# Transposes of context and probabilities by SBUF-to-SBUF transfers, output products in f16, and a new order

## The diff under test

The context's and the probabilities' transposes leave TensorE. ScalarE and VectorE (for the context ScalarE and GpSimd) first write high and low f16 parts in SBUF, and a transposing transfer on SyncE's queue writes them transposed into SBUF: one of 128 x 768 for each sequence's context, two of 128 x 1024 for its probabilities. The products with `wo`, `wff` and `wproj`, in f32 before, are three f16 products each, with new high and low parts of both sides; ScalarE and GpSimd make those of the activations. The retention stages get two further banks, those that the transposes used. The loads of `qkvff`, `W1` and `W2` move to ScalarE's queue; warming products of TensorE at the start are 24 and then groups of four between the first stages; the stages' order is new on all engines.

```diff
+            def transpose_context(t, b):
+                n, par = 4 * t + b, b % 2
+                sp.wait_ge(sem("hi_done"), n + 1)
+                sp.wait_ge(sem("lo_done"), n + 1)
+                need(sp, sem("v_done"), n - 1)
+                need(sp, sem("ct_in"), 16 * n)
+                sp.dma_start_transpose(c_t[:, par, :, :, :].rearrange("p j k n -> p (j k) n"),
+                                       c_16[:, par, :, :].rearrange("p j n -> p (j n)")
+                                       ).then_inc(sem("ct_in"), 16)
+
+            def transpose_probs(t, b, pair):
+                n, par = 4 * t + b, b % 2
+                sp.wait_ge(sem(f"p_lo{pair}_ready"), n + 1)
+                need(sp, sem("pv_done"), 2 * n - 3 + pair)
+                need(sp, sem(f"pt_in{pair}"), 16 * n)
+                sp.dma_start_transpose(p_t[:, par, pair, :, :, :].rearrange("p x k n -> p (x k) n"),
+                                       p_16[:, par, pair, :, :].rearrange("p x n -> p (x n)")
+                                       ).then_inc(sem(f"pt_in{pair}"), 16)
...
-            def context_transposed(t, b):
...
             def keys(t, b):
                 n, par = 4 * t + b, b % 2
-                pe.wait_ge(sem("ct_ready"), n + 1)
+                pe.wait_ge(sem("ct_in"), 16 * (n + 1))
...
-            def probs_transposed(t, b, pair):
...
-                pe.wait_ge(sem(f"p_hi{pair}_ready"), n + 1)
-                pe.wait_ge(sem(f"p_lo{pair}_ready"), n + 1)
+                pe.wait_ge(sem(f"pt_in{pair}"), 16 * (n + 1))
...
             def WO(u):
...
                 for h in range(2):
-                    last = mm(bank(u, "WO")[:, 0:C], o_t[:, h, :, :], wo[:, h, :], start=(h == 0), stop=(h == 1))
+                    o = bank(u, "WO")[:, 0:C]
+                    mm(o, o_hi[:, h, :, :], wo_hi[:, h, :], start=(h == 0), stop=False)
+                    mm(o, o_hi[:, h, :, :], wo_lo[:, h, :], start=False, stop=False)
+                    last = mm(o, o_lo[:, h, :, :], wo_hi[:, h, :], start=False, stop=(h == 1))
...
                 for e in range(4):
-                    mm(bank(u, "ACC")[:, 0:C], ff_g[:, e, :], wff[:, e, :], start=(e == 0), stop=False)
+                    o = bank(u, "ACC")[:, 0:C]
+                    mm(o, ff_hi[:, e, :], wff_hi[:, e, :], start=(e == 0), stop=False)
+                    mm(o, ff_hi[:, e, :], wff_lo[:, e, :], start=False, stop=False)
+                    mm(o, ff_lo[:, e, :], wff_hi[:, e, :], start=False, stop=False)
...
-            def context_taken(t, b):
...
             def probs_high(t, b, pair):
-                n = 4 * t + b
-                act.wait_ge(sem("pt_done"), 2 * n + 1 + pair)
-                need(act, sem("pv_done"), 2 * n - 1 + pair)
-                copy(p_hi[:, pair, :, :], p_pt[:, :].rearrange("p (j n) -> p j n", j=4), P_UP
-                     ).then_inc(sem(f"p_hi{pair}_ready"), 1)
+                n, par = 4 * t + b, b % 2
+                act.wait_ge(sem("exp_done"), 4 * n + 2 * pair + 2)
+                need(act, sem(f"pt_in{pair}"), 16 * (n - 1))
+                copy(p_16[:, par, pair, 0, :].rearrange("p (i n) -> p i n", i=2), prob[:, par, 2 * pair:2 * pair + 2, 0:MF],
+                     P_UP).then_inc(sem(f"p_hi{pair}_ready"), 1)
...
-                low_part(p_lo[:, pair, :, :], p_pt[:, :].rearrange("p (j n) -> p j n", j=4),
-                         p_hi[:, pair, :, :], P_UP).then_inc(sem(f"p_lo{pair}_ready"), 1)
+                need(dve, sem(f"pt_in{pair}"), 16 * (n - 1))
+                low_part(p_16[:, par, pair, 1, :].rearrange("p (i n) -> p i n", i=2), prob[:, par, 2 * pair:2 * pair + 2, 0:MF],
+                         p_16[:, par, pair, 0, :].rearrange("p (i n) -> p i n", i=2), P_UP
+                         ).then_inc(sem(f"p_lo{pair}_ready"), 1)
...
-        SHARED = {"OT": r1, "WO": r1, "TR": r0, "QK": r1, "GA": r0, "FFN": r0, "VR": r1, "T2": r1, "Y": r0, "ACC": r0,
-                  "YT": r1, "T3": r1, "Ha": r1, "Hb": r0, "O2": r1, "ST0": r0, "ST1": r1}
...
+        r2, r3 = p_ct, p_pt
+        SHARED = {"OT": r0, "WO": r0, "TR": r0, "GA": r0, "FFN": r0, "ST0": r0, "Y": r0,
+                  "QK": r1, "VR": r1, "T2": r1, "ST1": r1, "YT": r1,
+                  "T3": r2, "Ha": r2, "O2": r2, "ACC": r3, "Hb": r3}
```

More of the change, by code:

```diff
@@ L457, in step @@
                 run(load_context, t + 1, 1)
-                run(load_mask, t, 2)
-                run(load_xq, t + 2)
+                run(load_mask, t, 3)
+                run(store, t - 19)
+                run(load_context, t + 1, 2)
+                run(transpose_probs, t, 0, 0)
+                run(load_xr, t - 1)
+                run(transpose_probs, t, 0, 1)
+                run(transpose_probs, t, 1, 0)
+                run(transpose_context, t + 1, 0)
+                run(load_xq, t + 3)
@@ L460, in step @@
+                run(transpose_probs, t, 1, 1)
                 run(load_context, t + 1, 3)
[L461 to L465, removed]
+                run(transpose_context, t + 1, 1)
+                run(transpose_probs, t, 2, 0)
+            for t in range(-3, T + 19):
                 step(t)
@@ L492, in wait_busy @@
                 keep_busy(8)
-            def context_transposed(t, b):
[L495 to L505, removed]
             def keys(t, b):
                 n, par = 4 * t + b, b % 2
-                pe.wait_ge(sem("ct_ready"), n + 1)
+                pe.wait_ge(sem("ct_in"), 16 * (n + 1))
                 if n == 0:
-                    pe.wait_ge(sem("wkv_split"), 2)
+                    pe.wait_ge(sem("wk_in"), 66)
                 need(pe, sem("v_lo_ready"), n)
@@ L967, in _ @@
[L967 to L973 removed]
+                (XT, 0): [(keep_warm, 1)],
+                (Q, 0): [(keep_warm, 2)],
@@ L974, in _ @@
+                (Hb, 5): [(FFN, 7)],
+                (ACC, 6): [(wait_busy, 3), (YT, 7)],
+                (O2, 5): [(ACCff, 7), (ACC, 7)],
+                (T3, 6): [(wait_busy, 4)],
+                (Hb, 6): [(wait_busy, 5)],
+                (T3, 7): [(wait_busy, 6)],
+                (Ha, 7): [(O2, 6)],
             }
-            run = runner(moved, [])
+            run = runner(moved, [(keys, 0, 0)])
             def step(t):
                 run(scores, t, 0, 0)
+                run(YT, t - 3)
+                run(keys, t, 1)
@@ new lines, in step @@
+                run(scores, t, 2, 0)
+                run(attend, t - 1, 3, 1)
+                run(VR, t - 2)
+                run(scores, t, 2, 1)
+                run(T2, t - 2)
+                run(keys, t, 3)
+                run(FFN, t - 2)
+                run(scores, t, 2, 2)
+                run(values, t, 3)
+                run(O2, t - 4)
+                run(scores, t, 2, 3)
+                run(attend, t, 0, 0)
+                run(attend, t, 0, 1)
+                run(scores, t, 3, 0)
@@ L1029, in step @@
[L1029 removed]
                 run(values, t + 1, 0)
[L1031 to L1036 removed]
+                run(OT, t - 1)
+            for t in range(-1, T + 4):
                 step(t)
@@ new lines, in step @@
+                run(probs_high, t, 2, 1)
+                run(y_squares, t - 2)
+                run(exps, t, 3, 0)
+                run(context_high, t + 1, 2)
+                run(exps, t, 3, 1)
+                run(keys_high, t + 1, 0)
+                run(exps, t, 3, 2)
+                run(exps, t, 3, 3)
+                run(OT, t - 1)
+                run(probs_high, t, 3, 0)
+                run(probs_high, t, 3, 1)
+                run(values_high, t + 1, 0)
+                run(context_high, t + 1, 3)
@@ L1346, in _ @@
+                run(keys_high, t + 1, 1)
+                run(y_high, t - 2)
+                run(squares_sum, t - 1)
+                run(Ha, t - 3)
+                run(values_high, t + 1, 1)
+                run(Hb, t - 3)
             for t in range(-1, T + 3):
@@ L1812, in step @@
-                run(y_variance, t - 3)
+                run(ACC, t - 3)
+                run(ffn_norm, t - 3)
+                run(keys_low, t, 2)
+                run(mask_scores, t, 1, 2)
+                run(GA, t - 2)
+                run(mask_scores, t, 1, 3)
+                run(q_norm, t + 2)
+                run(T2, t - 2)
+                run(output_taken, t - 1, 3)
+                run(values_low, t, 2)
+                run(mask_scores, t, 2, 0)
+                run(gate_out, t - 2)
                 run(probs_low, t, 0, 0)
-                run(mask_scores, t, 1, 2)
@@ L1844, in step @@
                 run(mask_scores, t, 3, 3)
+                run(y_variance, t - 2)
+                run(Q, t + 1)
                 run(probs_low, t, 2, 1)
+                run(probs_low, t, 2, 0)
+                run(y_norm, t - 2)
+                run(keys_low, t + 1, 0)
+                run(output_taken, t, 1)
                 run(values_low, t + 1, 0)
-                run(T2, t - 2)
-            for t in range(-2, T + 3):
+            for t in range(-2, T + 4):
                 step(t)
@@ new lines, in step @@
```

(24 more changed lines are left out.)

1300 lines of the change are left out of this document (720 added, 580 removed).

## The computation

```python
# cross attention, 16 heads of 16; context is (32, 257, 192)
q, k, v = norm(x) @ Wq, context @ Wk, context @ Wv
attn = softmax(q @ k.T * 16 ** -0.5 + mask)
x = x + (attn @ v) @ Wo
# retention: w_qkvff gives q, k, v and ff
h = norm(x)
y = (xpos(q) @ xpos(k).T * decay) @ v
y = silu(h @ w_gated.T + b_gated) * groupnorm(y)
x = h + x + gelu(ff) @ w_ff.T + y @ w_proj.T + b_proj
# feed-forward
x = x + gelu(norm(x) @ ternary(W1).T + b1) @ ternary(W2).T + b2
```

## Baseline

| what | before |
|---|---|
| time, median of 3 (range) | 372.88 us (372.37 to 373.0) |
| profiled execution, its time | 373.25 us |
| its span | 370.4 us |
| TensorE (PE) busy | 339.8 us, 92% |
| weight loads (PEld) busy | 270.2 us, 73% |
| VectorE (DVE) busy | 288.0 us, 78% |
| ScalarE (ACT) busy | 247.9 us, 67% |
| GpSimd (POOL) busy | 236.3 us, 64% |
| TensorE on the chain that ended last | 61% |
| DMA, bytes moved | 20.32 MB |

### Its profile

One profiled execution on the slowest core, in us unless ns is written; L12 is line 12 of the kernel. 1 busy time (PEld: TensorE's weight loads), 2 busy tenths in 40 slices (PEclk: granted clock), 3 DMA queues, 4 the chain that ended last, 5 costly groups with the idle time before them and its releaser, 6 DMA issues.

```text
span 370.4 us, 11920 instructions
## 1 busy us (share of the span) xinstructions
PE 339.8 (92%) x4240; PEld 270.2 (73%) x4240; DVE 288.0 (78%) x857; ACT 247.9 (67%) x636; POOL 236.3 (64%) x393
## 2 busy tenths in 40 slices
PE   7787768999999999999999999999999998889785
PEld 5565456887778787887787887887877886577564
DVE  1357688899988988788888887898789788856643
ACT  1369667897988875977688768866975793251322
POOL 2240758465378567876688859866786576684480
PEclk9589699999999999999999999999999999999999
DMA  6583265752110210030012112000010001000000
GB/s 192 154 287 86 64 124 159 147 93 85 33 37 16 76 50 10 16 81 24 25 36 59 41 35 80 7 19 3 9 44 18 3 2 31 2 0 18 0 2 29
DMA packets 33337, 20.32 MB, mean 55 GB/s; under 512 B 12704, under 2 KB 32384, under 8 KB 33280
## 3 DMA queue, kind: packets, MB, share of 16 engines
q1 hardware_dynamic: 32832, 19.18, 19.6%
q10 hardware_dynamic: 448, 0.39, 0.4%
HBM read 18.47 MB, written 1.10 MB: 53 GB/s over the span
## 4 chain that ended last, share of the span: by engine, by line
PE 61%; POOL 15%; DVE 10%; issue 6%; ACT 3%; DMA 2%; SPq 1%; DVEq 0%; POOLq 0%; ACTq 0%
PE p_pt L559 6%; PE p_s L544 4%; PE p_r L781 2%; PE p_ct L504 2%; PE p_r L637 2%; PE p_r L587 2%; PE p_o L576 2%; PE p_s L546 2%; PE p_s L545 2%; PE p_kv L528 2%; PE p_kv L516 2%; PE p_r L606 2%; POOL c L1868 1%; POOL w_t L1936 1%; PE p_o L578 1%
## 5 line engine op out<-in xcount | busy, mean ns | idle before, releaser
L1077 ACT ACTIVATE prob_raw<-sm,neg_max 128x257 f32<-128x257 f32 x128 | 64.5, 505 | 3.6 <-DVE neg_max L1379 3.4
L1379 DVE CUSTOM_DVE_ANT_0 sm<-p_s,mask_b 128x257 f32<-128x257 f32 x128 | 51.8, 419 | 10.8 <-PE p_s L546 8.3
L1356 DVE SCALAR_TENSOR_TENSOR p_lo<-p_pt,p_hi 128x512 f16<-128x512 f32 x64 | 43.9, 686 | 5.0 <-ACT p_hi L1043 4.8
L1043 ACT ACTIVATE p_hi<-p_pt 128x512 f16<-128x512 f32 x64 | 37.9, 592 | 14.1 <-PE p_pt L559 13.9
L559 PE MATMUL p_pt<-ident,prob_raw 128*128 128x128 f32 x256 | 40.0, 279 | 2.4 <-DVE p_lo L1356 1.9
L1868 POOL TENSOR_TENSOR c<-ctx_s,c 128x384 f16<-128x384 f32 x32 | 29.8, 930 | 17.1 <-ACT c L1043 17.0
L559 PEld LDWEIGHTS p_pt<-ident,prob_raw 128*128 128x128 f32 x256 | 27.8, 141 | 6.3 <-issue 3.9
L1401 DVE COPY o_raw<-p_o 32x64 f32<-32x64 f32 x128 | 27.4, 214 | 5.2 <-PE p_o L578 2.1
L576 PE MATMUL p_o<-v_s,p_hi 128*128 128x64 f16 x256 | 29.2, 194 | 1.3 <-DVE p_lo L1356 1.3
L1043 ACT ACTIVATE c_t<-p_ct 128x768 f16<-128x768 f16 x32 | 25.8, 805 | 5.9 <-PE p_ct L504 5.8
L578 PE MATMUL p_o<-v_s,p_lo 128*128 128x64 f16 x256 | 29.1, 194 | 0.0
(11 more groups left out here) (304 smaller groups left out, 1200.1 us busy)
## 6 DMA issues: line engine op xcount, KB each, us to landing
ctx_s<-in_ctx SPq DMA_DIRECT2D x32, 192.0 KB, 2.6
mask_b<-mask_dram SPq DMA_DIRECT2D x32, 64.2 KB, 3.1
w_n<-in_w SPq DMA_DIRECT2D x2, 1024.0 KB, 8.4
qkvff_n<-in_qkvff SPq DMA_DIRECT2D x1, 1280.0 KB, 6.8
xq<-in_x SPq DMA_DIRECT2D x8, 128.0 KB, 2.0
xr<-in_x SPq DMA_DIRECT2D x8, 128.0 KB, 2.7
out<-qkvff_n SPq DMA_DIRECT2D x8, 128.0 KB, 2.5
vl<-vl_dram SPq DMA_DIRECT2D x4, 224.0 KB, 6.1
```

The lines of the kernel that those rows point to most:

```text
L1043: return nc.scalar.activation(o, i, ACT.Copy, scale=scale)
L1077: nc.scalar.activation(prob[:, par, g, :], sm[:, g, :], ACT.Exp, bias=neg_max[:, g:g + 1], scale=-1.0, accum_out=sums[:, b, g:g + 1]).then ...
L1356: return v.scalar_tensor_tensor(out=o, in0=x, scalar=scale, in1=high, op0=ALU.mult, op1=ALU.subtract)
L1379: v.tensor_tensor_reduce(sm[:, g, :], p_s[half][:, 0:M], mask_b[:, b, :], -(HD ** -0.5), HUGE, ALU.add, ALU.min, neg_max[:, g:g + 1]).then ...
```

## Expected

The prediction took TensorE's order and amount of work to bound 60 to 300 us, with VectorE as the floor after the change. 372.9 less 25 in the middle and 7 at the ends gave about 341 us, between 323 and 364.

## Timing with the edit

The kernel now needs 4.0% more time.

The changed kernel is slower: 387.33 us (median of four runs, 386.01 to 391.24) against 372.94 us, a ratio of 1.040 with a 95% interval of 1.032 to 1.048. The forecast was 341 us. The profiled execution took 388.23 us with a span of 386.4 us (before: 370.4).

A forecast was written before the change was run, and what follows sets the result against it.

The forecast's parts named there:

- TensorE bounds the middle, and the change relieves it: From 60 to 300 us, TensorE's order and amount of work bind; its need falls from 238.0 to about 192 us.
- The output products in three f16 products cost less than in f32: Retention's feed-forward product: twelve f16 instructions take about 1.5 us a block against 1.94; with two smaller products, perhaps 1 saved.
- VectorE keeps its work: From 60 to 300 us, low parts are only read from SBUF instead of PSUM; VectorE's 206.6 us set the floor.
- The middle 25 us shorter: The stretch from 60 to 300 us takes about 215 us, 25 less, as two dependent engines don't both reach the floor.
- The ends 7 us shorter, from four retention banks: At the ends, with TensorE busy 56.6 of the last 71 us, four banks and earlier stages save 7 us.
- The rival, transfers one after another on one queue, about 386 us: Transposing transfers share one queue: 3.5 us per 256 KB, 38 us a block, about 386 us; slower given 0.18.

## Looking back

### Why the prediction was wrong

**The main cause.** The change took 26.1 us of work off TensorE (339.8 to 313.7 us busy) and got nothing for it in the middle, because VectorE, with GpSimd close behind, became the limit: it was busy for 186.5 of the 200 us from 100 to 300 us (171.2 before; its low parts of the probabilities alone rose from 43.9 to 57.0 us over the run), and the pace stayed at 8.66 us a sequence (8.70 before). With three quarters of VectorE's low part of the probabilities left out the same kernel took 375.5 us in place of 387.3. And the start, whose order was rewritten, lost 17.6 us by the fifth sequence (its keys at 79.6 us, before at 62.0), which the middle, at the old pace, never made up. The first finding explains why the kernel is not faster, the second why it is slower. The first is shown by the shortened low part; of the second the place is shown, and its cause only in part (below). With the front of the start put back and three quarters of the low part left out it took 370.3 us, a little less than the 372.9 of the kernel before.

**TensorE bounds the middle, and the change relieves it: right, with a size off.** From 60 to 300 us TensorE's work was to fall from 238.0 to about 192 us; it fell to 211.7. That stretch of the new kernel holds part of its late start, though; from 100 to 300 us it fell from 198.8 to 179.4. So the term was about twice too large. One part of that is read from the traces: the 384 score products of the attention kept TensorE busy for 41.2 us before and 52.0 after, while in the new order two of them follow within 0.15 us of each other less often (28 times in place of 48, counted on the first of each three), and the warming products took 18.2 us in place of 14.0. The rest is not settled; the end did not hang on it.

**The output products in three f16 products cost less than in f32: right.** The twelve f16 products that replace the feed-forward's eight f32 ones start in one block between 206.1 and 207.3 us, 1.5 us with the last one's length, as forecast, against 1.94 us.

**"VectorE keeps its work": the step that failed.** The forecast took reading the probabilities from SBUF in place of PSUM for a change of address. It changed the price. The low part took 686 ns with one operand in PSUM (671 to 693) and takes 905 on average with both in SBUF (678 to 2,378), 57.0 us in place of 43.9 over the run. The address itself cost nothing: the 12 low parts that met almost no GpSimd work took 686 ns as before. The price is the wait for GpSimd: all 30 low parts of more than 720 ns end 0.54 to 0.55 us after the end of a GpSimd operation that ran as they began. The longest one shows it: where GpSimd works for 2.42 us on a tile in SBUF from 170.24 us, the low part that begins at 170.83 takes 2.38. The keys' low part, the same instruction with its first operand still in PSUM, kept its 675 to 696 ns. With the new high and low parts of the activations on GpSimd and ScalarE, GpSimd is also busier (171.9 of 200 us; 147.6 before), so there is more to meet. The Trainium skill, "SBUF — State Buffer", section "SBUF: two separate sides", has a rule by which an instruction of VectorE with two inputs in SBUF and one of GpSimd that reads SBUF exclude each other for their whole length; this case's trace agrees in the pair just told. That the wait is what the low part pays is read from the trace; no run took GpSimd's work away from it or put the operand back into PSUM.

**The middle 25 us shorter: wrong**, by that step. The floor was taken as VectorE's old 206.6 us with some loss on top; VectorE's work itself rose, and the middle gained nothing. By an estimate from the windows, 240 us of the middle now hold 224 us of VectorE's work (186.5 of 200) in place of 206.6, and VectorE was busy for 93% of the time where the forecast had 96 (206.6 of 215): about 18 of the missing 25 us are the added work, the other 7 the lower share. Over the run the low parts of the probabilities are 13.1 of the 17.0 us that VectorE's work rose.

**The ends 7 us shorter, from four retention banks: wrong.** The forecast looked at the end and not at the start, though the diff gave all engines a new order. The end, from the last exponential to the last instruction, went from 54.9 to 59.6 us (370.4 - 315.5; 386.4 - 326.8). The start lost 17.6 us. What was read in the trace: the first query is loaded behind twelve small vector loads, SyncE's queue stands 13.5 us at a transfer whose data isn't ready, the fourth context's transfer is issued behind that and the projections' weights, and TensorE waits 9.1 us for sums that ScalarE now forms later. What was shown: with the front of the start put back the kernel took 383.7 us, 3.6 less and near the noise, though the first scores came at 23.8 us in place of 29.7; taking the fifth context ahead of the ternary stage as well gave the fifth keys at 65.2 us but 383.0 us in all, since the sixth came only 1 us earlier; cutting the ternary stage's work to almost nothing gave 2 us at the ninth sequence, and the kernel before with the same cut stayed at 372.5. **Open** is thus what holds back the last 8 us of the start, after these repairs. Three things are in question. The first is SyncE's in-order queue: with the projections' weights moved ahead of the fourth context's transfer, that transfer was issued 5.0 us later and the kernel took 7.7 us longer, so it can hold the start; but in the change as made it does not hold much of it, since with all 96 transposing transfers left out, and so nothing waiting on the queue for the probabilities, the fifth keys still came at 78.3 us (79.6). The second is the chains of waits across the five engines. The third, which neither the forecast nor an experiment weighed, is TensorE's granted clock: from 60 to 80 us it was 0.68 of the full one (1.00 before), after 10 us in which TensorE was busy for 1.48. The chain that ended last spends 11.2 us there on TensorE at the lower level, 1.2 GHz, and by an estimate the upper one would have made that up to 5.6 us shorter.

**The rival, transfers one after another on one queue, about 386 us: the right number by the wrong way.** The kernel took 387.3 us, but with all 96 transposing transfers left out it took 386.9, at the same pace. One of 128 x 1024 landed in 3.3 us, close to the 3.5 estimated; sixty-four of those and thirty-two of the context's overlapped with the work. Where the queue was seen to matter is the order in which it was told to issue, in the start.

### What to carry to other kernels

When an operand moves from PSUM to SBUF, price the instruction that reads it again: with both inputs in SBUF an instruction of VectorE can be held by GpSimd, so look at how busy GpSimd is in that stretch. Before counting what the limiting engine saves, work out the second engine's new load; at 171 of 200 us it has little left, and it gives the floor. And when a change rewrites the order of the stages, compare how far the work has come at a few marks (here the keys of the first, fifth and ninth sequence), since what the start loses is carried to the end, while a transfer that waits for its data holds every load behind it on its queue. Look there at TensorE's granted clock too: here the work behind such waits ran at the lower level.

### What the hardware showed that was not expected

In this kernel VectorE's and GpSimd's instructions block each other where both of VectorE's inputs are in SBUF. VectorE's two low parts in a row in the kernel after (start, length; the line has two instructions, of 0.68 us from 170.22 and 2.38 us from 170.83):

```profile
170.22 2.98 DVE L1502 SCALAR_TENSOR_TENSOR p<-prob_raw,p 128x512 f16<-128x512 f32 x2
173.13 0.68 DVE L1636 COPY scratch<-p_r 128x512 f32<-128x512 f32 x1
```

GpSimd at the same time, in the same columns:

```profile
170.24 2.42 POOL L2162 TENSOR_TENSOR w_n<-vr,batch_mask 128x1024 f32<-128x1024 f32 x1
```

GpSimd's operation ends at 172.66 us and the second low part at 173.21, 0.55 us later: it looks as if nearly the whole instruction, 0.69 us when undisturbed, waited and then ran. The same holds over the run, by the trace's intervals: of the 64 low parts, 12 fell where GpSimd was busy for less than a tenth of their time and took 686 ns on average; 41 fell where it was busy for more than nine tenths and took 985; the 30 that took more than 720 ns all end 0.54 to 0.55 us after a GpSimd operation's end. In the kernel before, with an operand in PSUM, the 30 that fell where GpSimd was busy for more than nine tenths took 686 ns. GpSimd's own operations grew too: its product for the high queries took 704 ns on average (616 before).
